# First attention with stationary values on column halves, totals by a matmul of ones over added weights, and plain float32 scores on 64 rows a head

## What was changed

Keys and queries stay plain float32, 64 rows to a head: one matmul a head, the two heads of a pair on the upper and the lower 64 rows of the array. In `weigh` the values (128x64) are stationary, each head on one half of the array's columns, and the weights (128 columns) stream, so the outputs come out with channels on the partitions and are no longer turned. The totals come from a matmul of ones (128x64) over the three blocks of weights, which VectorE has added; the result holds each total on 64 partitions. VectorE takes the reciprocal of that whole 128x512 block, and the DMA queue keeps rows of it for a later check, whose bounds are inverted to fit.

```diff
-        keys = sb("f_key_parts", [P, 3, PAIRS, 2, P], F32R)
-        queries_high = sb("queries_high", [P, PAIRS, 2, 3, P], F32R)
-        queries_low = sb("queries_low", [P, PAIRS, 2, 3, P], F32R)
-        own = lambda head: slice(64*head, 64*head+64)
-        other = lambda head: own(1-head)
+        keys = sb("f_key_parts", [P, 3, PAIRS, P])
+        queries = sb("f_query_parts", [P, PAIRS, 3, P])
+        own = lambda head: slice(L0_HD*head, L0_HD*head+L0_HD)
         probs = sb("f_probs", [P, 4, L0_HEADS, 3, P])
-        values = sb("f_values", [P, VALUE_SLOTS, L0_HEADS, E])
-        inv_total = sb("f_inv_total", [P, L0_HEADS])
-        heads_out = sb("f_heads_out", [P, INNER])
+        values = sb("f_values", [P, VALUE_SLOTS, L0_HEADS, L0_HD])
+        ones = sb("f_ones", [P, L0_HD])
+        summed = sb("f_summed", [P, L0_HEADS, P])
+        inv_total = sb("f_inv_total", [P, 2, PAIRS, P])
+        out_whole = sb("f_out_whole", [P, PAIRS, P])
...
-        p_out = psum("pf_out", [P, 2, 512])
-        outs = p_out[:, :, 0:4*E].rearrange("p b (h e) -> p b h e", e=E)
+        p_out = psum("pf_out", [P, PAIRS, P])
+        p_totals = psum("pf_totals", [P, PAIRS, P])
...
+            def keep_totals(w):
+                sp.wait_ge(inverted, w)
+                for head in range(2):
+                    sp.dma_start(totals[L0_HD*head:L0_HD*head+L0_HD, w-1, :],
+                            inv_total[L0_HD*head:L0_HD*head+1, w%2].rearrange("o m (c e) -> o (m c) e", e=L0_HEADS)).then_inc(
+                            totals_kept[w%2], 16)
...
+                if is_window(n-8): keep_totals(n-8)
             load_next(sp)
+            for w in range(RING-8, WINDOWS+1): keep_totals(w)
+            for n in range(2): sp.wait_ge(totals_kept[n], 16*WINDOWS)
...
             def score(n, pair):
                 ws = windows_of(n)
                 if pair == 0:
-                    pe.wait_ge(keys_high_ready, n+1)
-                    pe.wait_ge(keys_low_ready, n+1)
-                    pe.wait_ge(queries_repeated, 2*ws[-1])
-                    pe.wait_ge(queries_low_ready, ws[-1])
+                    pe.wait_ge(keys_kept, n+1)
+                    pe.wait_ge(queries_kept, ws[-1])
                 if 4*n+pair: pe.wait_ge(exps, 4*n+pair)
                 slots = sorted(w%3 for w in ws)
                 q = slice(slots[0]*P, (slots[-1]+1)*P)
                 for head in range(2):
-                    for m, queries in enumerate((queries_high, queries_low)):
-                        mm = pe.matmul(p_scores[:, head, q], keys[:, n%3, pair, head, :],
-                                queries[:, pair, head].rearrange("p s q -> p (s q)")[:, q], start=m == 0, stop=m == 1)
+                    mm = pe.matmul(p_scores[:, head, q], keys[own(head), n%3, pair, :],
+                            queries[own(head), pair].rearrange("p s q -> p (s q)")[:, q], start=True, stop=True,
+                            tile_position=(L0_HD*head, 0))
                 mm.then_inc(scored, 1)
-            def weigh(w, heads):
-                if heads[0] == 0:
-
-                    if w == 1: pe.wait_ge(cleared, 1)
+            def weigh(w, half):
+                if half == 0:
                     pe.wait_ge(v_stored, w+2)
                     if w > 1: pe.wait_ge(divided, w-1)
-
-                if heads[0]%4 == 0: pe.wait_ge(masked, masked_by(w+1, heads[0]//4))
-                for h in heads:
+                pe.wait_ge(masked, masked_by(w+1, half))
+                for pair in (2*half, 2*half+1):
                     for b, n in enumerate((w-1, w, w+1)):
-                        mm = pe.matmul(outs[:, h//4, h%4, :], probs[:, n%4, h, w%3, :], values[:, n%VALUE_SLOTS, h, :],
-                                start=b == 0, stop=b == 2, skip_group_check=True)
-                if heads[-1] == L0_HEADS-1: mm.then_inc(weighed, 1)
+                        for head in range(2):
+                            mm = pe.matmul(p_out[own(head), pair, :], values[:, n%VALUE_SLOTS, 2*pair+head, :],
+                                    probs[:, n%4, 2*pair+head, w%3, :], start=b == 0, stop=b == 2,
+                                    tile_position=(0, L0_HD*head), skip_group_check=True)
+                if half == 1: mm.then_inc(weighed, 1)
+            def total(w):
+                if w == 1: pe.wait_ge(cleared, 1)
+                pe.wait_ge(blocks_added, 2*w)
+
+                if w > 1: pe.wait_ge(inverted, w-1)
+                for head in range(2):
+                    mm = pe.matmul(p_totals[own(head), :, :], ones[:, :], summed[:, head::2, :], start=True, stop=True,
+                            tile_position=(0, L0_HD*head))
+                mm.then_inc(totalled, 1)
...
                 if is_position(i): score(i, 0)
-                if is_window(i-3): turn_out(i-3)
-                if is_window(i-2): weigh(i-2, range(0, 4))
+                if is_window(i-2): weigh(i-2, 0)
                 if is_position(i): score(i, 1)
                 if is_window(i-3): project_out(i-3)
                 if is_position(i+2): turn_keys(i+2)
                 if is_position(i): score(i, 2)
-                if is_window(i-2): weigh(i-2, range(4, 6))
+                if is_window(i-2): weigh(i-2, 1)
                 if is_position(i+5): turn_x(i+5)
                 if is_position(i): score(i, 3)
                 if is_window(i+2): turn_queries(i+2)
-                if is_window(i-2): weigh(i-2, range(6, 8))
+                if is_window(i-2): total(i-2)
                 if is_position(i+4): project(i+4)
...
-                if n >= 4: act.wait_ge(weighed, n-3)
+                if n >= 4: act.wait_ge(totalled, n-3)
...
                 act.wait_ge(keys_turned, n+1)
                 if n >= 3: act.wait_ge(scored, 4*(n-2))
-                for head in range(2):
-                    ins = act.copy(keys[own(head), n%3, :, head, :], p_turn[own(head)])
-                ins.then_inc(keys_high_ready, 1)
+                act.copy(keys[:, n%3, :, :], p_turn[:, :, :]).then_inc(keys_kept, 1)
             def queries_part(w):
                 act.wait_ge(queries_turned, w)
                 if w >= 4: act.wait_ge(scored, 4*(w-1))
-                for head in range(2):
-                    ins = act.copy(queries_high[own(head), :, head, w%3, :], p_turn[own(head)])
-                ins.then_inc(queries_high_ready, 1)
-
-                act.wait_ge(queries_high_ready, w)
-                for head in range(2):
-                    act.copy(queries_high[other(head), :, head, w%3, :],
-                            queries_high[own(head), :, head, w%3, :].bitcast(F32)).then_inc(queries_repeated, 1)
+                act.copy(queries[:, :, w%3, :], p_turn[:, :, :]).then_inc(queries_kept, 1)
             def out_part(w):
-                act.wait_ge(outs_turned, w)
+                act.wait_ge(divided, w)
                 if w > 1: act.wait_ge(projected, w-1)
-                act.copy(out_turned_high[:, :, :], p_turn[:, :, :]).then_inc(out_high_ready, 1)
+                act.copy(out_turned_high[:, :, :], out_whole[:, :, :]).then_inc(out_high_ready, 1)
             for i in STEPS:
                 if is_position(i+3): store_values(i+3)
                 if is_position(i): exponentiate(i, 0)
-                if is_window(i-3): out_part(i-3)
                 if is_position(i): exponentiate(i, 1)
                 if is_position(i+2): keys_part(i+2)
                 if is_position(i): exponentiate(i, 2)
                 if is_position(i): exponentiate(i, 3)
                 if is_window(i+2): queries_part(i+2)
                 if is_position(i+5): split_x(i+5)
+                if is_window(i-2): out_part(i-2)
...
-            def keys_part(n):
...
-            def queries_part(w):
...
             def out_part(w):
                 dve.wait_ge(out_high_ready, w)
-                if w > 1: dve.wait_ge(projected, w-1)
-                dve.tensor_tensor(out_turned_low[:, :, :], p_turn[:, :, :], out_turned_high[:, :, :].bitcast(F32),
+                dve.tensor_tensor(out_turned_low[:, :, :], out_whole[:, :, :], out_turned_high[:, :, :].bitcast(F32),
                         ALU.subtract).then_inc(out_low_ready, 1)
+            def add_blocks(w):
+                heads = lambda half: slice(4*half, 4*half+4)
+                for half in range(2):
+                    dve.wait_ge(masked, masked_by(w+1, half))
+                    if half == 0 and w > 1: dve.wait_ge(totalled, w-1)
+                    dve.tensor_tensor(summed[:, heads(half), :], probs[:, (w-1)%4, heads(half), w%3, :],
+                            probs[:, w%4, heads(half), w%3, :], ALU.add).then_inc(partly_added, 1)
+                for half in range(2):
+                    dve.wait_ge(partly_added, 2*(w-1)+half+1)
+                    dve.tensor_tensor(summed[:, heads(half), :], summed[:, heads(half), :],
+                            probs[:, (w+1)%4, heads(half), w%3, :], ALU.add).then_inc(blocks_added, 1)
             def divide(w):
```

(51 more changed lines are left out.)

## The computation

```python
xn = (x - mu) * jax.lax.rsqrt(var + LN_EPS) * ln_g + ln_b
qk, v = jnp.split(xn @ w_qkv.T, 2, axis=-1)
bq = to_buckets(qk) * dh ** (-0.5)             # (heads, windows, 128, 64)
bk = _look_around(to_buckets(qk), -1.0)        # (heads, windows, 384, 64)
bv = _look_around(to_buckets(v), -1.0)
bq = bq * jnp.cos(qf) * qs + _rotate_half(bq) * jnp.sin(qf) * qs
bk = bk * jnp.cos(freqs) * inv_s + _rotate_half(bk) * jnp.sin(freqs) * inv_s
sim = jnp.einsum('bwie,bwje->bwij', bq, bk)
sim = jnp.where(mask[None], NEG, sim)
attn = jax.nn.softmax(sim, axis=-1)
out = jnp.einsum('bwij,bwje->bwie', attn, bv)
return out.reshape(...) @ w_out.T
```

## The kernel as it stood

| | |
|---|---|
| time of the kernel, median | 1132.3 us |
| span of the profiled execution (slowest core) | 1123.1 us; 1120.0 to 1123.1 over the cores |
| mean granted TensorE clock of the cores | 0.955 to 0.959 |
| busy, whole span: PE, DVE, ACT, POOL | 987.0, 584.7, 613.2, 352.2 us |
| busy from 200 to 350 us: PE, DVE, ACT, POOL | 150.00, 92.97, 87.03, 85.09 us |
| exponentials of a pair (L546) | 136, mean 774 ns |
| masks (L383), GpSimd | 128, mean 1163 ns |
| products with the turning tables (L610), VectorE | 132, mean 681 ns |
| division of the outputs (L655), VectorE | 32, mean 692 ns |
| waits of PE for ACT at the scores (L487), 60 to 500 us | 5.0 us in 8 waits |

### One profiled run, no edit

One profiled execution on the slowest core, in us unless ns is written; L12 is line 12 of the kernel. 1 busy time (PEld: TensorE's weight loads), 2 busy tenths in 40 slices (PEclk: granted clock), 3 DMA queues, 4 the chain that ended last, 5 costly groups with the idle time before them and its releaser, 6 DMA issues. The chain is left out here.

```text
span 1123.1 us, 17186 instructions; the slowest of 8 cores (1120.0 to 1123.1 us)
## 1 busy us (share of the span) xinstructions
PE 987.0 (88%) x6507; PEld 762.8 (68%) x6507; DVE 584.7 (52%) x1204; ACT 613.2 (55%) x812; POOL 352.2 (31%) x362
## 2 busy tenths in 40 slices
PE   0679999999999999994799999969899969999493
PEld 0468999999999999894599999958732312322362
DVE  4755666666666666534455655379900260220684
ACT  1366555555555555532555444335399757898321
POOL 2455555555555555521210100024400000000140
PEclk9989999999999999997799999989999988999897
DMA  7200000000000020001000000006657333100000
GB/s 215 56 15 11 10 11 11 11 11 11 11 11 11 11 77 17 1 2 33 1 1 2 1 1 1 1 29 173 167 120 136 88 88 82 37 12 1 14 1 20
DMA packets 36816, 42.30 MB, mean 38 GB/s; under 512 B 4715, under 2 KB 31211, under 8 KB 36619
## 3 DMA queue, kind: packets, MB, share of 16 engines
q1 hardware_dynamic: 36731, 41.17, 14.6%
HBM read 33.55 MB, written 7.60 MB: 37 GB/s over the span
## 5 line engine op out<-in xcount | busy, mean ns | idle before, releaser
L2290 ACT ACTIVATE probs<-scores 128x1536 f32<-128x1536 f32 x132 | 185.2, 1451 | 38.3 <-PE scores L2240 30.0
L502 PE MATMUL pf_out<-f_values,f_probs 128*128 128x65 f32 x1536 | 182.0, 272 | 0.0
L502 PEld LDWEIGHTS pf_out<-f_values,f_probs 128*128 128x128 f32 x1536 | 180.8, 192 | 0.0
L546 ACT ACTIVATE f_probs<-pf_scores 128x768 f32<-128x768 f32 (+2 forms) x136 | 105.3, 774 | 129.0 <-PE pf_scores L487 125.2
L383 POOL TENSOR_TENSOR f_probs<-f_probs,seen 128x512 f32<-128x512 f32 x128 | 146.2, 1163 | 30.7 <-ACT f_probs L546 30.5
L2257 PE MATMUL out_strips<-probs,V_all 128*32 128x512 f32 x792 | 108.3, 616 | 0.0
L487 PE MATMUL pf_scores<-queries_high,f_key_parts 128*128 128x384 f32 (+2 forms) x272 | 98.7, 366 | 9.5 <-ACT f_probs L546 6.8
L487 PE MATMUL pf_scores<-queries_low,f_key_parts 128*128 128x384 f32 (+2 forms) x272 | 89.4, 331 | 0.0
L1181 ACT ACTIVATE hidden<-p_h,b 128x512 f32<-128x512 f32 x64 | 44.2, 690 | 76.9 <-PE p_h L1134 76.1
L610 DVE TENSOR_TENSOR f_products<-pf_qk,f_turns 128x512 f32<-128x512 f32 x132 | 84.0, 681 | 2.4 <-PE pf_qk L431 2.3
L1210 DVE TENSOR_TENSOR h_low<-hidden,h_high 128x512 fp32r<-128x512 f32 x64 | 56.0, 874 | 48.2 <-ACT h_high L1184 47.3
(11 more groups left out here) (240 smaller groups left out, 2255.0 us busy)
## 6 DMA issues: line engine op xcount, KB each, us to landing
k_parts<-parts SPq DMA_DIRECT2D x16, 384.0 KB, 3.1
key_rows<-k_parts SPq DMA_DIRECT2D x48, 128.0 KB, 5.8
f_turns<-in_turned SPq DMA_DIRECT2D x34, 128.0 KB, 2.1
X<-in_x SPq DMA_DIRECT2D x8, 512.0 KB, 11.9
ffn_weights<-in_w SPq DMA_DIRECT2D x2, 1024.0 KB, 8.9
query_rows<-q_parts SPq DMA_DIRECT2D x24, 64.0 KB
w_qkv_whole<-in_w_qkv SPq DMA_DIRECT2D x1, 1024.0 KB, 12.5
key_rows<-in_kpos SPq DMA_DIRECT2D x8, 128.0 KB, 3.8
```

The costliest lines, as they stand in the source:

```text
L502: mm = pe.matmul(outs[:, h//4, h%4, :], probs[:, n%4, h, w%3, :], values[:, n%VALUE_SLOTS, h, :], start=b == 0, stop=b == 2, skip_group_ch ...
L546: act.activation(probs[:, n%4, 2*pair:2*pair+2, slots[0]:slots[-1]+1, :].rearrange("p h s q -> p h (s q)"), p_scores[:, :, slots[0]*P:(slo ...
L2290: act.activation(probs[:, n%4, 0:(end-first)*BANK], scores[:, n%2, 0:end-first, :].rearrange("p a b -> p (a b)"), ACT.Exp).then_inc(exps_d ...
```

## Timing with the edit

Change in run time: +7.0%.

The changed kernel takes 1223.7 us in the median of 10 runs (1205.8 to 1266.1), the kernel before 1132.1 us beside it: 1.0697 times as long, with an interval of 1.0647 to 1.0747. Ratios, and the single times here and in the experiments, are of runs in which both dies kept nearly the same granted clock; the median of the changed kernel is of all its ten runs. The profiled execution took 1206.2 us.

A forecast was written before the change was run, and what follows sets the result against it. VectorE was to become the limit: its period near 13.0 us, a second chain 13.4, with collisions 13.8. That gained 0.2 us in 32 periods, 6 us, giving 1126 us, range 1106 to 1172.

The forecast's parts named there:

- Two halves of the array's columns, and of its rows, work side by side: On TensorE, the values were expected to take 2.6 us a period and a pair of scores to stay near 0.7 us.
- TensorE's own work: TensorE's need per period in the changed stage, put at 11.8 us against 14.06 us between turnings of the keys before.
- The reciprocal costs 3.35 us: On VectorE, the reciprocal grows from 8 to 512 elements, estimated from 6.25 ns an element between 44 and 96 elements.
- Four block sums cost 2.7 us: On VectorE, the additions of the blocks of weights for the totals, counted at 2.7 us in its period.
- sums slowed by the masks: VectorE's sums slowed by GpSimd's masks, named as a way to end slower, at 1140 us.
- VectorE's period: VectorE's operations and a wait for ScalarE's copy in each period, together near 13.0 us, making VectorE the limit.
- the second chain: Totals, reciprocal, multiplication, ScalarE's copy, value copy, exponential, then second score to the next totals, said to close at 13.4 us.
- a wait for ScalarE's copy: The only wait counted in VectorE's period, 0.8 us.
- the forecast's own 0.9 us for the totals: On TensorE, the time the totals were said to add to a period, 0.9 us.
- the 13.8 us of the forecast: The period taken with collisions, 0.2 us gained in each of 32 periods, 6 us in all.
- The strongest way to end slower: On TensorE, row halves not side by side: 1.3 us for a pair of scores, period near 15.3 us, 1175 us.

## Afterwards

### Why the prediction was wrong

The forecast was 1126 us, slightly faster, in a range to 1172 us; the kernel became 7% slower than its 1132 us, and took 1206 us in the profiled execution. The main cause: the totals by ones put a reciprocal of 512 elements (3.36 us) and four block sums (4.7 us) into one closed loop of VectorE and TensorE, which lengthens the period of the first attention, from one window's reciprocal to the next, from 14.04 to 16.00 us; and with TensorE waiting 1.8 us in each of these periods, its granted clock falls in most of them and the mean is 17.09 us. Over the first 25 periods that is 49 us and 27 us; the last six cost 14 us more, and the first division comes 9 us earlier. With the reciprocal alone left out the kernel took 1112 us; with it left out and the output addition moved ahead of the last sums, 1091 us.

Point by point, in the order of the forecast:

- **Two halves of the array's columns, and of its rows, work side by side:** the times agree with it. A pair of scores takes 0.85 us, not the estimated 1.3 us of four passes in turn, and the values 1.53 us a half window, not 2.79. But TensorE's own work was put at 11.8 us a period (the terms give 11.9), and with the reciprocal left out and the output addition moved, where nothing else held TensorE up, it showed 13.28: scores 0.85 instead of 0.7 us a pair, totals 1.0 instead of 0.9, values 2.9 instead of 2.6, and the turnings of keys, queries and x 1.5 instead of the 1.1 us before. The 0.7 us held for one of the four pairs of scores before the change; the others took 0.78 to 0.80. The gain at hand on TensorE was 0.76 us a period, not 2.2.
- **The reciprocal costs 3.35 us:** right, 3.358 us. The cost per element from short rows of the same operation held for 512 elements.
- **Four block sums cost 2.7 us:** the step that failed first. They cost 4.7 us. The forecast put them at 0.68 us each, which is what VectorE's products of that size took before the change, with one operand in PSUM; the sums have both in SBUF and meet GpSimd's work there. At the end of the stage, where GpSimd is idle, the same four take 2.5 us. VectorE and GpSimd of the changed kernel there:

```profile
564.92 1.28 DVE L616 TENSOR_TENSOR f_summed<-f_probs 128x512 f32<-128x512 f32 x2
566.12 1.29 DVE L620 TENSOR_TENSOR f_summed<-f_summed,f_probs 128x512 f32<-128x512 f32 x2
```

```profile
559.35 2.26 POOL L390 TENSOR_TENSOR f_probs<-f_probs,seen 128x512 f32<-128x512 f32 x2 [3.42 <-ACT f_probs L537]
568.15 1.16 POOL L390 TENSOR_TENSOR f_probs<-f_probs,seen 128x512 f32<-128x512 f32 x1 [6.54 <-ACT f_probs L537]
```

  In the steady part GpSimd works beside them without a break, and is slowed as well (two masks 3.16 us, not 2.26):

```profile
318.80 2.31 POOL L379 TENSOR_TENSOR f_queries<-f_products 128x256 f32<-128x256 f32 x2
321.07 3.16 POOL L390 TENSOR_TENSOR f_probs<-f_probs,seen 128x512 f32<-128x512 f32 x2
```

  With the masks before a window thinned, the second pair of sums fell from 2.78 to 1.93 us with VectorE's instructions unchanged. The forecast did name sums slowed by the masks as a way to 1140 us; that mechanism is there, but it was left out of the sum and put at 14 us in all, where the four sums are 2.0 us longer in each of the 25 steady periods.
- **VectorE's period is near 13.0 us, the second chain 13.4:** the second step that failed. VectorE's operations were added up with a wait for ScalarE's copy and none for TensorE's totals. But TensorE's turning (transposing) of x waits for VectorE's output addition, which the change had put behind all sums, and the totals come behind it; so 2.85 us of TensorE (x, scores, queries, totals) stand between the output addition and the next reciprocal, and VectorE, after its small operations there, waits 1.40 us in each period even at the full clock. With the addition moved between the sums and nothing taken away the period was 14.92 us instead of 16.00. The second chain (totals, reciprocal, product, ScalarE's copies and exponential, scores up to the next totals) was added up wrongly: its terms, with the forecast's own 0.9 us for the totals, give 14.1 us and not 13.4. With the second pair of sums left out, where this chain holds the period, it measured 14.13 to 14.19 us. So this chain alone left nothing to gain on the 14.04 us before, and the 13.8 us of the forecast were out of reach.
- The granted clock was not in the sum. It cost 1.09 us a period, about 27 us. With TensorE's wait filled by twelve transposes of no use each of the first 25 periods was 16.00 us, the granted clock of the stage 1.00, and the kernel took 1180 and 1187 us.
- The strongest way to end slower was said to be row halves that work in turn, with 1.3 us for a pair of scores and 1175 us. A pair took 0.85 us; the kernel ended slower by another way.

The Trainium skill, "GPSIMD Engine Reference", section "1. Specifications", says that GpSimd shares its SBUF interfaces with VectorE and contends with VectorE's instructions that have two SBUF inputs. The traces agree: the sums and, without the reciprocal, the low part (0.69 us, then 1.49) are slowed, while the reciprocal, which reads PSUM, took 3.36 us in every place, with masks beside it too, and the products 0.68 us. The Trainium skill, "SBUF — State Buffer", section "SBUF: two separate sides", has one of the two wait for the whole instruction of the other. The runs show both slowed, from 0.64 to 1.03 and 1.39 us a sum and from 1.15 to 1.6 us a mask, and don't settle whether that is waiting in turn.

Left open: why a wait of 1.8 us lowered the clock in most periods of the changed kernel (19 of 25 on the slowest core) but, in the run with thinned masks, only in 8 of the 48 periods with the same wait, which stood there between periods with a wait of 0.9 us. What a wait of 1.8 us costs when it stands alone in a stage was not tried, nor was another place for the turned x than the PSUM tensor that it shares with the projected output.

### What to carry to other kernels

Before work is moved from TensorE to VectorE, write down the new order of each engine and follow every wait until it closes: a wait for an old, cheap operation (here the output addition) becomes part of the longest loop once new work is put ahead of it. Size a VectorE operation with both inputs in SBUF by rows in which GpSimd was as busy as it will be. A loop that leaves TensorE idle in each period can cost twice, in the wait and in the clock: waits of 1.8 us did here, waits of 0.7 to 0.9 us did not. And the form in which totals arrive sets the price of inverting them: 8 numbers a row took 0.21 us before the change, 512 numbers take 3.36 us; a layout that keeps both the new products and the 8 numbers was not tried.

### What the runs showed of the hardware

- Twelve transposes of no use, put where TensorE waited, took the granted clock of the stage from 0.93 to 1.00 and the time from 1206 to 1180 us in the profiled executions.
- The four f32 passes of two matmuls on 64 rows each took 0.85 us with 384 columns; in turn they would take an estimated 1.3 us, by the 1.06 us in which eight f32 passes of 512 columns ran on quarters of the array's columns.
- Four VectorE sums of 128x512 f32 with both operands in SBUF took 4.7 us beside GpSimd's masks and additions, and 2.5 us with GpSimd idle.
- A reciprocal of 128x512 f32 takes 3.36 us, 4.9 times a product of the same size (0.69 us), with its operand in PSUM.
